# Eight tables looked up on TensorE instead of seven, 71 gathers instead of 75, and another order of the steps of the tiles

### What does this kernel compute?

```python
e = jnp.stack([tbl_0[ids[:, 0]], ..., tbl_25[ids[:, 25]]], axis=1)      # 512 x 26 x 128, float32
combined = jnp.concatenate([e, r_dense_x[:, None, :]], axis=1)          # 512 x 27 x 128
interact = jnp.einsum('bfd,bgd->bfg', combined, combined)
z = interact[:, _TRIU_I, _TRIU_J]                                       # 512 x 351 pairs
h = jnp.concatenate([z, r_dense_x], axis=1)                             # 512 x 479
h = jnp.maximum(h @ W_top1 + b_top1, 0.0)                               # 479 x 512
h = jnp.maximum(h @ W_top2 + b_top2, 0.0)                               # 512 x 256
y = h @ W_top3                                                          # 256 x 1
```

### What does the change do?

One more hot table leaves 18 gathered ones. `WIDE`, the number of gathered tables that have an array of their own, goes from 3 to 2; the last tile thus has 17 gathers of 128 rows, and the first three have 18 each. A tile has five chunks instead of six. Between the lookups, the transposes of a chunk stand one table later, and seven chunks are turned before the Grams instead of eight. From there one table `ORDER` gives the order of all steps of all tiles, in which the layers of each tile stand between the Gram units of the next one. The two halves of layer 1's weights get a semaphore each.

```diff
-HOT = 7
+HOT = 8
-WIDE = 3
+WIDE = GATHERED % 4
-CHUNK_STARTS = (*range(0, FIRST_HOT - 2, CHUNK), FIRST_HOT - 2, FIRST_HOT)
+CHUNK_STARTS = (*range(0, FIRST_HOT, CHUNK), FIRST_HOT)
-EARLY = CHUNKS + 2
-TRANSPOSES = ((0, 1, 2, 4, 4, 4), (0, 1, 2, 4, 6, 6))
+EARLY = HOT - 1
-TAIL = (("gram", 0), ("layer 3", 1), ("turn", 0), ("gram", 1), ("gram", 2), ("turn", 1), ("gram", 3), ("dense", 2),
-        ("turn", 2), ("gram", 4), ("pairs", 2), ("turn", 3), ("gram", 5), ("layer 2", 2), ("turn", 4), ("gram", 6),
-        ("layer 3", 2), ("gram", 7), ("dense", 3), ("pairs", 3), ("layer 2", 3), ("layer 3", 3))
+ORDER = (*(("turn", k) for k in range(EARLY, 7)),
+         ("turn", 7), ("gram", 0), ("dense", 0), ("gram", 1), ("gram", 2), ("turn", 8), ("gram", 3), ("turn", 9),
+         ("gram", 4), ("pairs", 0), ("turn", 10), ("gram", 5), ("layer 2", 0), ("turn", 11), ("gram", 6), ("layer 3", 0),
+         ("turn", 12), ("gram", 7), ("dense", 1), ("turn", 13), ("pairs", 1), ("turn", 14), ("layer 2", 1),
+         ("gram", 8), ("layer 3", 1), ("turn", 15), ("gram", 9), ("gram", 10), ("turn", 16), ("gram", 11), ("dense", 2),
+         ("turn", 17), ("gram", 12), ("pairs", 2), ("turn", 18), ("gram", 13), ("layer 2", 2), ("turn", 19), ("gram", 14),
+         ("layer 3", 2), ("gram", 15), ("dense", 3), ("pairs", 3), ("layer 2", 3), ("layer 3", 3))
...
             def layer_1_dense(t):
                 if t == 0:
-                    pe.wait_ge(w1_landed, 32)
+                    pe.wait_ge(w1d_landed, 16)
                     pe.wait_ge(dense_t_landed, 16)
...
             def layer_1_pairs(t):
...
+                if t == 0:
+                    pe.wait_ge(w1p_landed, 16)
...
             for i in range(HOT):
                 look_up(i)
                 if i + 2 < HOT:
                     spread_ids(i + 2)
-                if i == 0:
+                if i == 1:
                     pe.wait_ge(ident_ready, 1)
-                if i < CHUNKS:
+                if i >= 1:
+                    transpose_chunk(i - 1)
+            for step, i in ORDER:
+                if step == "gram":
+                    gram(i)
+                elif step == "turn":
                     transpose_chunk(i)
-            for k in range(CHUNKS, EARLY):
-                transpose_chunk(k)
-            for t in range(2):
-                for u in range(UNITS):
-                    gram(t * UNITS + u)
-                    if u == 0 and t == 1:
-                        layer_3(0)
-                    for k in transposes_after(t, f"unit {u}"):
-                        transpose_chunk(k)
-                layer_1_dense(t)
-                layer_1_pairs(t)
-                for k in transposes_after(t, "layer 1"):
-                    transpose_chunk(k)
-                layer_2(t)
-                for k in transposes_after(t, "layer 2"):
-                    transpose_chunk(k)
...
# VectorE and ScalarE, in their loops over the lookups
-                move_chunks(range(i - 1, i) if i else ())
+                move_chunks(range(i - 2, i - 1) if i >= 2 else ())
...
-            move_chunks(range(CHUNKS, EARLY))
+            move_chunks(range(HOT - 2, EARLY))
```

More of the change, by code:

```diff
@@ L187, in build @@
         row_numbers_ready = sem("row_numbers_ready")
-        w1_landed = sem("w1_landed")
+        w1d_landed = sem("w1d_landed")
+        w1p_landed = sem("w1p_landed")
         w23_landed = sem("w23_landed")
@@ L278, in build @@
         l3_row = ps_m[0:1, 0, BANK - P:BANK]
[L280 to L286, removed]
         block = ctx.enter_context(nc.Block())
@@ L308, in _ @@
             sp.dma_start(second_sb[:], second).then_inc(second_landed, 16)
-            sp.dma_start(w1d_sb[:], w1_dense).then_inc(w1_landed, 16)
+            sp.dma_start(w1d_sb[:], w1_dense).then_inc(w1d_landed, 16)
             sp.dma_start(dense_sb[:], dense_t).then_inc(dense_t_landed, 16)
-            sp.dma_start(w1p_sb[:], w1_pairs).then_inc(w1_landed, 16)
+            sp.dma_start(w1p_sb[:], w1_pairs).then_inc(w1p_landed, 16)
             sp.dma_start(w2_sb[:], w2.rearrange("(k p) n -> p k n", p=P)).then_inc(w23_landed, 16)
@@ L509, in _ @@
                     spread_ids(i + 2)
-                if i == 0:
+                if i == 1:
                     pe.wait_ge(ident_ready, 1)
-                if i < CHUNKS:
-                    transpose_chunk(i)
-            for k in range(CHUNKS, EARLY):
-                transpose_chunk(k)
-            for t in range(2):
-                for u in range(UNITS):
-                    gram(t * UNITS + u)
-                    if u == 0 and t == 1:
-                        layer_3(0)
-                    for k in transposes_after(t, f"unit {u}"):
-                        transpose_chunk(k)
-                layer_1_dense(t)
-                layer_1_pairs(t)
-                for k in transposes_after(t, "layer 1"):
-                    transpose_chunk(k)
-                layer_2(t)
-                for k in transposes_after(t, "layer 2"):
-                    transpose_chunk(k)
[L530 to L534, removed]
+                if i >= 1:
[4 more added lines that the diff above has]
+                elif step == "turn":
+                    transpose_chunk(i)
                 elif step == "dense":
@@ L624, in layer_1_out @@
                                       ALU.add, ALU.max).then_inc(h1_dve, 1)
[L626 to L637, removed]
+            for step, i in ORDER:
                 if step == "gram":
-                    gram_out(2 * UNITS + i)
+                    gram_out(i)
                 elif step == "turn":
-                    move_chunks((LAST_CHUNK + i,))
+                    move_chunks((i,))
                 elif step == "pairs":
@@ L645, in _ @@
                     move_y(i)
+                if (step, i) == ("gram", UNITS + 1):
+                    dve.memset(xt[:, BATCH // 2:BATCH, VECTORS:ROWS], 0.0).then_inc(pads_zeroed, 1)
         @block.scalar
```

### What does the profiler show before the change?

How to read it: one execution, slowest core, us unless ns; L and a number is a source line. 1 busy time by engine, 2 the same in 40 slices (tenths; PEclk the granted TensorE clock), 3 DMA queues, 4 the chain that set the end, 5 groups by cost and what they waited for, 6 DMA issues and landing times.

```text
span 118.4 us, 2479 instructions
## 1 busy us (share of the span) xinstructions
PE 103.8 (88%) x724; PEld 92.0 (78%) x724; DVE 81.2 (69%) x199; ACT 77.7 (66%) x196; POOL 76.2 (64%) x82
## 2 busy tenths in 40 slices
PE   5989999978999799475999990999998999997892
PEld 5958887857886598364998980999897999985890
DVE  6499999999997229978304998221499993779311
ACT  5499999998997339955045996104579864769031
POOL 6877777878777776777777777777767765000000
PEclk9999999999999999999999999589999999999999
DMA  3996565373999221221211211212212222000000
GB/s 53 270 210 181 119 201 188 79 217 108 263 407 297 59 71 46 61 60 46 67 45 54 60 52 46 67 46 51 67 48 55 58 57 65 3 0 0 6 0 1
DMA packets 6104, 11.20 MB, mean 95 GB/s; under 512 B 2342, under 2 KB 3623, under 8 KB 5962
## 3 DMA queue, kind: packets, MB, share of 16 engines
q1 hardware_dynamic: 3676, 6.10, 18.0%
q0 software_dynamic: 2400, 4.92, 15.9%
q10 hardware_dynamic: 14, 0.01, 0.1%
HBM read 11.02 MB, written 0.00 MB: 93 GB/s over the span
## 4 chain that ended last, share of the span: by engine, by line
POOL 46%; PE 27%; issue 15%; DVE 8%; DMA 2%; ACT 0%; POOLq 0%
POOL rows L343 37%; PE ps_m L472 9%; POOL rows L348 8%; PE ps_g L452 7%; DVE z L254 7%; PE ps_m L495 5%; PE ps_t L429 2%; PE ps_m L465 2%; DMA rows<-streamed_table_dram,row_numbers 2%; PE ps_t L472 2%; POOL xt L335 1%; DVE xt L237 1%; DVE y L572 0%; DVE z L567 0%; PE ps_m L403 0%
## 5 line engine op out<-in xcount | busy, mean ns | idle before, releaser
L343 POOL DMA_INDIRECT rows<-streamed_table_dram,row_numbers x48 | 48.1, 1001 | 14.6 <-issue 14.6
L254 DVE COPY z<-ps_g 32x56 f32<-32x56 f32 x128 | 32.7, 255 | 15.4 <-PE ps_g L452 13.8
L254 ACT COPY z<-ps_g 32x56 f32<-32x56 f32 (+1 forms) x128 | 32.9, 257 | 10.2 <-PE ps_g L452 8.5
L452 PE MATMUL ps_g<-xt 128*123 128x112 f32 x256 | 30.1, 272 | 0.7 <-DVE z L254 0.7
L452 PEld LDWEIGHTS ps_g<-xt 128*123 128x123 f32 x256 | 28.6, 187 | 1.7 <-DVE z L254 1.2
L592 DVE TENSOR_TENSOR onehot<-ps_g,codes_sb 125x1024 fp32r<-125x1024 f32 (+1 forms) x14 | 20.2, 1480 | 1.6 <-PE ps_g L377 1.6
L429 PE MATMUL ps_t<-ident,rows 128*128 128x128 f32 x80 | 12.8, 278 | 8.8 <-DMA rows<-streamed_table_dram,row_numbers 8.8
L429 PEld LDWEIGHTS ps_t<-ident,rows 128*128 128x128 f32 x80 | 9.2, 141 | 11.5 <-DMA rows<-streamed_table_dram,row_numbers 10.5
L361 POOL DMA_INDIRECT rows<-streamed_table_dram,row_numbers x15 | 14.2, 946 | 4.6 <-issue 4.6
L395 PE MATMUL ps_m<-onehot,hi 125*128 125x512 f32 x56 | 15.2, 411 | 0.4 <-ACT hi L660 0.3
L472 PE MATMUL ps_m<-z,w1p_sb 128*128 128x128 f32 x112 | 14.4, 288 | 0.8 <-DVE z L254 0.8
(11 more groups left out here) (42 smaller groups left out, 86.9 us busy)
## 6 DMA issues: line engine op xcount, KB each, us to landing
table<-tbl_dram SPq DMA_DIRECT2D x7, 448.0 KB
rows<-streamed_table_dram SPq DMA_DIRECT2D x128, 0.5 KB
w1p_sb<-w_pairs_dram SPq DMA_DIRECT2D x1, 1024.0 KB
rows<-streamed_table_dram,row_numbers POOLq DMA_INDIRECT x63, 2.5
w_sb<-w_dram SPq DMA_DIRECT2D x1, 512.0 KB
table<-tbl_dram SPq DMA_DIRECT2D x7, 52.0 KB
rows<-r_dense_x_dram SPq DMA_DIRECT2D x1, 256.0 KB, 5.8
w1d_sb<-w_dense_dram SPq DMA_DIRECT2D x1, 256.0 KB
```

The source lines that it names most:

```text
L254: last = copy(dst, src)
L343: pool.indirect_dma_start(out=rows[:, t, f, :], out_offset=None, in_=streamed_table, in_offset=bass.IndirectOffsetOnAxis(ap=row_numbers[:, ...
L452: last = pe.matmul(ps_g[0:GRAM_ROWS, n % 2, g // GPB, at:at + GROUP * COLS], vectors[:, b * ROWS:b * ROWS + GRAM_ROWS], xt[:, b:b + GROUP, ...
```

### What were the times without the change?

| what | before |
|---|---|
| time, median of 3 runs (lowest, highest) | 119.72 us (119.14, 119.88) |
| profiled execution: its time, its span | 120.22 us, 118.4 us |
| TensorE matmul (PE) busy | 103.8 us, 88% of the span |
| VectorE (DVE) busy | 81.2 us, 69% |
| ScalarE (ACT) busy | 77.7 us, 66% |
| GpSimd (POOL) busy | 76.2 us, 64% |
| mean granted TensorE clock | 0.986 of full speed |

### Did it help?

The edit cost 4.9% of the run time.

The changed kernel took 125.41 us (median of 4 runs, 124.72 to 125.96), the kernel before, in its runs of that comparison, 119.59 us. The ratio is 1.0488, with a 95% interval of 1.0423 to 1.0552: slower by 4.9%. The ratios here leave out executions over 1.5% slower than the fastest of their own kernel, which takes out only two of the ten of the first experiment.

The account below looks back on a forecast made before the run. Bounds: the lookup train on TensorE and VectorE until the first Gram unit, then TensorE with gaps. First unit near 45.7, plus a 57.7 us stage and 12.9 us behind, gave a span near 116.3; predicted time 117.6 us, from 115.3 to 120.4.

Parts of the forecast that it names:

- nearly all waits for gathers in the tile stage should go: From first to last Gram unit: four gathers fewer and TensorE arriving later remove about 7 us, with 1.5 us of slow clock.
- the sum for that stage: First to last Gram unit: gather waits and slow clock removed, 2.5 us of new wait charged, 63.65 to about 57.7 us.
- the 8.8 us of waits for gathers: TensorE's standing for gathered rows, which the prediction placed between the first Gram unit at 41.88 and the last at 105.53.
- The 7 us that its sum took off: Tile stage: the waits for gathers expected to vanish, about 7 us.
- The cost of a lookup: Ahead of the first Gram unit: one more lookup adds about 4.75 us, less some 0.9, so that unit starts at about 45.7.
- The credit of 0.9 us: Ahead of the first Gram unit: a chunk fewer and no wait for its gathers save some 0.9 us of the lookup's cost.
- The tile stage: From first to last Gram unit: shrinks from 63.65 to about 57.7 us, so the last unit starts near 103.4.
- The new wait at the copies: First tile, where three Gram units follow closely: VectorE's eight copies a unit take 2.0 us; charged 2.5 us in all.
- The stage behind the last Gram unit: From the last Gram unit's start to the span's end: keeps its 12.9 us.
- The strongest rival named: Tile stage: gather waits were slack that the Grams' copies take over, lookup's 4.75 us barely half regained; about 121.5 us.
- The chance of 0.15 for slower: Whole kernel: probability 0.15 of being slower by over 1%, against 0.6 for faster by over 1% and 0.25 for within 1%.

Follow-up runs that it names:

- the first experiment: The changed kernel with 16 of SyncE's 128 single-row DMAs issued ahead of the last two table loads, 8 ahead of each: 119.90 us, ratio 1.0003.

### Why was the prediction wrong?

**The main cause.** The changed kernel is slower because a train of 128 DMAs on SyncE's queue, each of which fetches one table row, starts 5.6 us later, behind the load of the eighth table, and the transposes ("turn") of the last chunk of the last tile wait for its end. TensorE stands 3.14 us, and the Gram unit behind takes 3.14 us instead of 1.87. With 16 of the 128 issued ahead of the last two table loads, the changed kernel took 119.90 us, level with the kernel before (ratio 1.0003); with the train held back by as much in the kernel before and nothing else touched, that one took 125.17 us, ratio 1.0453.

**The step that failed** is the sentence that nearly all waits for gathers in the tile stage should go, as four gathers fewer are issued and TensorE comes later, and with it the sum for that stage, in which a wait for the single rows stands at nothing. The waits for GpSimd's gathers did go. But 128 rows of the last tile's last chunk are fetched one by one from SyncE's queue, which the change does not shorten but delays. Before, the turn of that chunk at 102.76 us came 3.90 us after the last single row's issue ended (98.86). After, the turn that had to wait came 1.04 us after that end (104.59 to 105.63). So the slack was some 2.9 us, and the train ended 5.7 us later. That leaves 2.9 us of wait, and as TensorE was free for the turn 0.3 us sooner than before, 3.14 us. The profile before had it on its page: 128 issues of 0.5 KB, and SyncE's timeline ends them at 98.86.

The prediction also read the 8.8 us of waits for gathers, which the profile page before gives for the whole span, as waits of this stage alone; 1.9 us of them lie ahead of the first Gram unit. The 7 us that its sum took off fits the four waits inside the stage (1.77, 0.82, 1.32 and 3.02 us).

**The cost of a lookup** was forecast at 4.75 us and measured as (43.24 − 9.76) / 7 = 4.78 us from one table's low part to the next; the last one started 4.93 us later than in the kernel before (43.24 against 38.31). The first Gram unit was forecast at 45.7 us and started at 46.51. The credit of 0.9 us, for a chunk fewer ahead of it and no wait for its gathers, was 0.3: from the last low part to the first Gram unit it took 3.27 us instead of 3.57. The wait of 0.65 us did go, but no chunk went. `ORDER` begins with the turn of an eighth chunk, so both kernels turn eight chunks ahead of the first Gram unit, the last two behind the last lookup.

**The tile stage** was forecast to shrink from 63.65 to 57.7 us. It measured 63.52 us (46.51 to 110.03), that is, hardly at all, and 4.9 us were lost between layer 2 of the third tile and the last Gram unit. With 16 of the single rows fetched early it measured 56.84 us (47.52 to 104.36), in an execution that kept the full clock, so the gain that was forecast exists once the train is out of the way. Up to layer 2 of the third tile the changed kernel had already made up 5.1 us (54.0 us from the first Gram unit against 59.1).

**The new wait at the copies** was charged 2.5 us in all. The place was right, behind the closely following Gram units of the first tile, but the queue was ScalarE's and not only VectorE's: ScalarE copied three units out before it moved a chunk of the second tile. It came as a wait of 2.36 us and a slower clock after it, with 3.01 us for a Gram unit and 4.36 for the pairs part, against 1.87 and 3.84; 1.7 us more that the charge did not have. Turning that chunk one Gram unit sooner, with 16 of the single rows fetched early, took the wait to 1.19 us and the time to 118.12 us, 1.5% less than the kernel before (ratio 0.985, 0.9804 to 0.9897).

**The stage behind the last Gram unit** was forecast to stay, and did: 12.9 us in both.

**The strongest rival named** gave 121.5 us through the copies taking over the waits' time. The direction was right and the mechanism was not: with the late train alone removed, the slower time was gone, though the copies stayed as they were. The chance of 0.15 for slower rested on that mechanism alone.

**The two halves of the change.** The new order with seven lookups took 121.46 us, 1.5% more than the kernel before; a chunk turned ahead of the first Gram unit then waits 3.26 us for its gathers, and the Gram unit behind takes 2.94 us. With eight lookups TensorE comes to that turn at 45.1 us, and in the changed kernel it did not wait. The eighth lookup in the old order was not measured.

### What carries over to other kernels?

When a step is added to a chain that several engines run through, list every queue that has work behind its copy of that step, the queues without busy time too, and compare the delay with the slack at the place where that work is waited for. A train of small DMAs that is issued for half of the kernel has no way to catch up: place its start by its end. And count a gap of some microseconds on TensorE as its length plus what a lower clock behind it can cost: here 3.14 us of gap brought 1.6 us more, in the Gram unit and layer 3 behind it.

### What did the runs show of the hardware?

- A 0.5 KB DMA with its row number in a register occupied SyncE for 0.50 us on average (64.45 us for 128), the register loads between them included; the issue by itself took 0.22 us. The Trainium skill, "DMA: Bandwidth & Descriptors", section "Issuing engines are not separate DMA queues", calls the time to initiate a DMA "usually small relative to the DMA itself". For one DMA of the train the trace can agree: from the start of the last issue to the turn that waited for its row it took 1.2 us (104.4 to 105.63). For the train as a whole the issue decided: the rows came at the pace of 0.50 us, and with 16 of them fetched sooner the kernel took 119.90 us instead of 125.41.
- Ten executions of one program, which in its profile has a TensorE gap of 2.35 us, had a mean granted clock of 1.0 in five cases and of 0.984 to 0.986 in five, with some 1.5 us, over 1% of the time, between the groups. In its profile the clock stayed at 1.00 behind the gap. In the changed kernel, and in the new order with seven lookups, gaps of 2.36 and 2.35 us were followed by 7.0 us at a mean clock of 0.76.
- Gaps of 3.14 and 3.00 us, in the changed kernel and in the kernel before with its train held back, were each followed by 3.6 us at a mean clock of 0.62; one of 3.26 us, in the new order with seven lookups, by 5.2 us at 0.67.
- Shorter gaps in a row were followed by a lowered clock in one kernel and not in another. With the train held back, the kernel before had gaps of 1.90, 1.14 and 1.04 us between 47.9 and 54.8 us, and the 6.0 us from 55 on ran at a mean clock of 0.72, with 4.74 us for the pairs part. In the untouched kernel before, gaps of 1.77, 0.82 and 1.32 us at the same place were followed by a clock of 1.00 and a pairs part of 3.74 us.
